# Graph convolutions with rings of eight strips and four gathered pairs in place of four strips and two pairs

## The chip, the cores and the metric

The kernel runs on one core of a Trainium2 chip. The metric is the device time of one execution in microseconds (us). Five engines work side by side and meet only through semaphores: PE (TensorE, matrix products), DVE (VectorE), ACT (ScalarE), POOL (GpSimd, which here issues the gathers) and SP (SyncE, which here issues the plain loads and stores).

## The reference

Two blocks follow each other over 50,000 nodes with 128 features and 25,000 edges. The first is a relational graph network of two layers; the second, the one that the change touches, is a pair of graph convolutions. In short:

```python
edge_index = jnp.stack([src, dst])
x = _layernorm(x + _L0_gnn_ref(edge_index, edge_type_9, x, ...), axis=-1)
x = _layernorm(x + _L1_gnn_ref(x, edge_index, W1, b1, W2, b2), axis=-1)

def _gcn_conv(x, src, dst, W, b):
    n = x.shape[0]
    deg = jax.ops.segment_sum(jnp.ones_like(dst, dtype=x.dtype), dst, num_segments=n)
    dinv = jnp.where(deg > 0, jax.lax.rsqrt(deg), 0.0)
    norm = dinv[src] * dinv[dst]
    h = x @ W
    msg = h[src] * norm[:, None]
    return jax.ops.segment_sum(msg, dst, num_segments=n) + b
```

Every node has a loop edge to itself. Both convolutions end in a relu; the second is followed by the addition of its block's input (the residual) and a layer norm.

## The kernel before

The program sorts the edges into slots, computes scales, runs two relational layers (names with `r_` in the trace, some 800 to 2420 us) and then the two convolutions, `k1` and `k2` (both `k_` in the trace). The change touches only `convolution`. `k1` (2426 to 2860 us) gathers from `x1` and writes `hs`; `k2` (2861 to 3363 us) gathers from `hs`, adds the residual `x1`, normalizes and writes the output. A barrier of all engines stands ahead of each stage. The trace names `x1` `dram_x` and `hs` `dram_hs`.

The 50,000 nodes are cut into 131 strips of 384 nodes. For each strip, in `k2`:

- POOL gathers edge source rows with indirect DMAs, 64 KB each. Two strips share five gathers (two for each strip, one split between both), into `xg` (L3007). POOL's code is written out for all 66 pairs; it has no loop. From the third pair on it waits until the strips that used the same buffers have been closed by PE.
- SP loads the strip's own rows (`xin`, L2964), degree rows (`c27`, L2968) and residual rows (`xres`, L2971), and stores the result (L2363). The step of strip j waits for PE to close j and issues the load of `xin` for j + 4; then it waits for the result of j - 2, stores it, and issues `c27` and `xres` for j + 2, in this order. So `xres` of a strip is asked for after the result of the strip four before it, whose buffer it takes, has been written.
- DVE builds selection matrices from indices (`sel`, L3049; `selp`, L3047, once for two strips), splits gathered rows into 16-bit pieces (`xh` L3061, `x2` L3063, shown as k_x), then for earlier strips finishes the norm (`rs` L3085, `shift` L3087) and adds the residual, with the statistics (`z` L3071, L3074, L3079).
- PE multiplies pieces by selections into `ps_h` (L3206, L3209), adds the strip's own rows (L3214, which closes the strip) and, one strip later, multiplies by the weights (L3188, L3193).
- ACT scales the residual rows into `xr` (L3125), copies `ps_h` to `ht` (L3121), writes the normalized result of strip j - 2 (L3156) and takes the square root for j - 1 (L3146), in this order in each step.

`k1` is the same without residual, norm and `selp`; its middle tile is split into pieces too.

All buffers over strips are rings of `QUAD` = 4; `xg`, `xh`, `x2`, `sel` and `selp` are rings of two pairs. On SP, DVE, ACT and PE, `each_strip_of` (L2387 to L2398) writes out the first four strips, makes a loop over four strips at a time (30 turns for 131 strips), and writes out the last seven. Buffer numbers are constants only because the loop body spans a whole ring. The order on each engine is the order of the code; nothing reorders it. A loop's turn ends in a register addition and a compare-and-branch (shown at L2394).

Of the kernel before, what the change touches and what calls it, by code (L numbers as in the profile page):

```python
# [21 lines left out]
BF16 = mybir.dt.bfloat16  # L22
# [2321 lines left out]

QUAD = 4
WR = 2 * TILES + 2 * BL
WG = 3 * BL
# [40 lines left out]

def each_strip_of(eng, sh, do):

    quads = (sh.NS - QUAD) // QUAD
    for q in range(QUAD):
        do(q, q, 0)
    with eng.Fori(1, quads) as quad:  # L2394
        for q in range(QUAD):
            do(quad * QUAD + q, q, quad)
    for j in range(quads * QUAD, sh.NS):
        do(j, j % QUAD, j // QUAD)  # L2398

# [504 lines left out]
def convolution(nc, sh, name, last, gathered, residual, to, l, dram, res):  # L2904
# [9 lines left out]
    with ExitStack() as ctx:  # L2914
# [12 lines left out]

        xg = t("xg", [P, 2, TILES, D])
        xh = t("xh", [P, 2, TILES, D])
        x2 = t("x2", [P, 2, TILES, D], BF16)  # L2930
        sel = t("sel", [P, 2, TILES, NSLOT], BF16)
        selp = t("selp", [P, 2, NSLOT])
        xin = t("xin", [P, QUAD, NSLOT])
        c27 = t("c27", [9 * BL, QUAD, P], BF16)
# [15 lines left out]
        consts, gate = sem("consts"), sem("gate")  # L2950
        own_in, c9_in, res_in, st_out = (sems_of(n_, QUAD) for n_ in ("own_in", "c9_in", "res_in", "st_out"))
        land = [res["landed"][name][2 * k:2 * k + 2] for k in range(3)]
        rest_sb, split_sb = sem("rest_sb"), sem("split_sb")
# [6 lines left out]
        with nc.Block() as block:  # L2960
            @block.sync
            def _(sp):
                def load_own(j, q):
                    sp.dma_start(xin[:, q, :], rows_of(gathered, j)).then_inc(own_in[q], 16)  # L2964

                def load_c9(j, q):
                    r = dram["rows16"][1].rearrange("r (s b p) -> s b r p", b=BL, p=P)
                    sp.dma_start(c27[:, q, :], r[bass.ds(j, 1), :, :, :].rearrange("o b r p -> (o b) r p")).then_inc(c9_in[q], 16)  # L2968

                def load_res(j, q):  # L2970
                    sp.dma_start(xres[:, q, :], rows_of(residual, j)).then_inc(res_in[q], 16)  # L2971

                for j in range(QUAD):
                    load_own(j, j)
                    load_c9(j, j)
                    if last:
                        load_res(j, j)
                def step(j, q, quad):
                    whole = not isinstance(j, int)
                    sp.wait_ge(closed, j + 1)  # L2980
                    sp.sem_inc(carried, 1)
                    if whole or j + QUAD < NS:
                        load_own(j + QUAD, q)
                    if whole or j >= 2:
                        k, qk = j - 2, (q - 2) % QUAD
# [8 lines left out]
                each_strip_of(sp, sh, step)  # L2994
                for k in (NS - 2, NS - 1):
                    sp.wait_ge(out_sb, k + 3)
                    sp.sem_inc(carried, 1)
                    move_rows(sp, sh, to, outb[:, k % QUAD, :], k, True, st_out[k % QUAD])
                for k in range(NS - QUAD, NS):
                    sp.wait_ge(st_out[k % QUAD], 16 * (k // QUAD + 1) + tail_extra(sh, to, k))  # L3000

            @block.gpsimd
            def _(pool):
                G = nc.gpsimd

                def gather(i, c, done):
                    G.indirect_dma_start(xg[:, i % 2, c, :], None, gathered[0:sh.N, :],  # L3007
                                         bass.IndirectOffsetOnAxis(ap=gi[:, i, c:c + 1], axis=0)).then_inc(done, 16)

                for i in range(PAIRS):  # L3010
                    s, j = i % 2, 2 * i
                    if i >= 2:
                        pool.wait_ge(closed, j - 3)
                        pool.sem_inc(gate, 1)
                    gather(i, 0, land[0][s])
                    gather(i, 1, land[0][s])
                    if i >= 2:
                        pool.wait_ge(closed, j - 2)
                        pool.sem_inc(gate, 1)
# [6 lines left out]
            def _(v):  # L3026
# [11 lines left out]
                def selections(j, q, quad):  # L3038

                    s, whole = q // 2, not isinstance(j, int)  # L3040
                    if q % 2 == 0:
                        if whole or j >= QUAD:
                            v.wait_ge(closed, j - 2)
                    words = at_of(gi, j // 2 if isinstance(j, int) else quad * 2 + s)
                    at = lambda c: words[:, TILES + c:TILES + c + 1].bitcast(FP32)
# [47 lines left out]
                def step(j, q, quad):  # L3093
                    whole = not isinstance(j, int)
                    if whole or j + 1 < NS:
                        selections(j + 1, (q + 1) % QUAD, quad if q < QUAD - 1 else quad + 1)
                        pieces(j + 1, (q + 1) % QUAD, quad if q < QUAD - 1 else quad + 1)
                    if last and (whole or j >= 2):
                        norm(j - 2, (q - 2) % QUAD)
                    if last and (whole or j >= 1):  # L3100
                        out(j - 1, (q - 1) % QUAD, quad if q else quad - 1)

                each_strip_of(v, sh, step)
                if last:
                    norm(NS - 2, (NS - 2) % QUAD)
                    out(NS - 1, (NS - 1) % QUAD, (NS - 1) // QUAD)
                    norm(NS - 1, (NS - 1) % QUAD)

            @block.scalar
            def _(act):  # L3110
# [18 lines left out]
                def rows_out(j, q, quad):  # L3129
                    act.wait_ge(o_ps, j + 1)  # L3130
                    if not isinstance(j, int) or j >= QUAD:
                        act.wait_ge(st_out[q], quad * 16)
# [17 lines left out]
                def normalize(j, q, quad):  # L3150
                    h = q % 2
                    act.wait_ge(shift_sb, j + 1)
                    if not isinstance(j, int) or j >= QUAD:
                        act.wait_ge(st_out[q], quad * 16)
# [5 lines left out]
                def step(j, q, quad):  # L3160
# [4 lines left out]
                    if not last and (whole or j >= 1):  # L3165
                        rows_out(j - 1, (q - 1) % QUAD, quad if q else quad - 1)
                    if last and (whole or j >= 2):
                        normalize(j - 2, (q - 2) % QUAD, quad if q >= 2 else quad - 1)
                    if last and (whole or j >= 1):
                        deviation(j - 1, (q - 1) % QUAD)  # L3170

                each_strip_of(act, sh, step)
                k = NS - 1
                if not last:
                    rows_out(k, k % QUAD, k // QUAD)
                else:
                    normalize(k - 1, (k - 1) % QUAD, (k - 1) // QUAD)
                    deviation(k, k % QUAD)
                    normalize(k, k % QUAD, k // QUAD)

            @block.tensor
            def _(pe):
# [13 lines left out]
                def step(j, q, quad):  # L3196
# [13 lines left out]
                    if whole or j >= 1:  # L3210
                        bias(j - 1, (q - 1) % QUAD, quad if q else quad - 1)
                    pe.wait_ge(own_in[q], quad * 16 + 16)
# [4 lines left out]
                    if whole or j >= 1:  # L3217
                        out(j - 1, (q - 1) % QUAD)

                each_strip_of(pe, sh, step)  # L3220
                bias(NS - 1, (NS - 1) % QUAD, (NS - 1) // QUAD)
                out(NS - 1, (NS - 1) % QUAD)
        clear(nc, sems)


def program(nc, x, src, dst, edge_type, w0, b0, w1, b1, w2, b2, xt, out, dram):
    sh = Shapes(x.shape[0], src.shape[0])
    ns = Slots(x.shape[0], src.shape[0])
    assert sh.NST % 2 == 0 and sh.N % NB == 0 and sh.NST >= 10 and ns.NS % 2 == 1 and ns.NS >= 3 * QUAD
    with ExitStack() as ctx:  # L3230
# [32 lines left out]
        with nc.Else():  # L3263
# [5 lines left out]
                        "b9": t("n_b9", [9, 2, D], BF16), "b27": t("n_b27", [9 * BL, 2, BL, D], BF16)})  # L3269
            for stage, count in (("c", 1), ("r1", 2 * QUAD + 2), ("r2", 2 * QUAD + 2), ("k1", 6), ("k2", 6)):  # L3270
                new["landed"][stage] = [ctx.enter_context(nc.semaphore(f"{stage}_landed{k}")) for k in range(count)]
# [49 lines left out]
```

## Time and profile before

| what | us |
|---|---|
| median of 3 runs (lowest, highest) | 3382.39 (3381.53, 3382.99) |
| profiled execution, its own time | 3366.22 |
| span of its trace, first to last instruction | 3363.0 |
| stage `k1`, first gather to first gather of `k2` | 2426.2 to 2861.4 |
| stage `k2`, first gather to the end | 2861.4 to 3363.0 |

The profiled execution took 16.2 us less than the median of the timed runs. All instruction times below are of that one execution, in us from the start of its span. A row of waits says which engine stood idle ahead of which line, and what released it; "issue" means that nothing which the profile shows was waited for.

### The profile page before, as it was taken

How to read it: one execution, taken by the hardware profiler on the slowest of the kernel's cores; microseconds unless marked ns; L12 is line 12 of the kernel's file. 1: busy time of each engine (PE TensorE's matmuls, PEld its weight loads, DVE VectorE, ACT ScalarE, POOL GpSimd, SP SyncE). 2: the span in 40 equal slices, each digit the busy share in tenths (PEclk: the TensorE clock that was granted, in tenths of full speed). 3: DMA queues.
4: the chain of work that ended last, by engine and by line, in shares of the span. 5: the costliest groups of instructions: out<-in, count | busy, mean ns of one | idle time of the engine just before them, and what ended most of it. 6: DMA issues, size and time to landing. Idle time of an engine off the chain costs nothing. (4 is left out here: it accounts for less than half of the span.)

```text
span 3363.0 us, 90775 instructions
## 1 busy us (share of the span) xinstructions
PE 2950.8 (88%) x27040; PEld 1847.2 (55%) x27068; DVE 2591.9 (77%) x7869; ACT 1801.0 (54%) x5112; POOL 2044.5 (61%) x2081
## 2 busy tenths in 40 slices
PE   4684849939999999996999999999799999899997
PEld 4573638825555555553555555555355555455554
DVE  4647979948888888884999999999655554799987
ACT  3250004415555555553777777777533333688887
POOL 0077730037777777774776666766377776666664
PEclk9996975659999999997999999999899999899999
DMA  0000020026666676763555554555366665677776
GB/s 16 1 3 2 2 86 22 3 63 177 187 189 187 185 185 186 185 187 102 150 147 146 147 145 144 145 147 147 97 175 176 175 177 162 181 213 210 213 204 165
DMA packets 342363, 456.79 MB, mean 136 GB/s; under 512 B 83868, under 2 KB 311893, under 8 KB 341717
## 3 DMA queue, kind: packets, MB, share of 16 engines
q1 hardware_dynamic: 276405, 333.18, 31.6%
q0 software_dynamic: 65824, 121.94, 17.3%
q8 instruction: 70, 1.15, 0.1%
q14 instruction: 64, 0.52, 0.1%
HBM read 317.78 MB, written 136.92 MB: 135 GB/s over the span
## 5 line engine op out<-in xcount | busy, mean ns | idle before, releaser
L2837 PE MATMUL r_ps_h<-r_sel,r_y 128*128 128x384 bf16 x2620 | 731.7, 329 | 27.3 <-DVE r_y L2618 25.4
L2727 ACT ACTIVATE r_y<-r_yt,n_rw 128x128 f32<-128x128 f32 (+1 forms) x1310 | 440.1, 392 | 442.0 <-DVE r_yt L2596 270.6
L2550 POOL DMA_INDIRECT r_xg<-dram_h,n_idx x524 | 506.3, 966 | 221.6 <-issue 218.9
L2550 POOL DMA_INDIRECT r_xg<-in_x,n_idx x524 | 518.6, 990 | 175.6 <-issue 164.4
L2837 PEld LDWEIGHTS r_ps_h<-r_sel,r_y 128*128 128x128 bf16 x2620 | 256.2, 98 | 360.0 <-DVE r_y L2618 171.3
L2837 PE MATMUL r_ps_h<-r_sel,r_yr 128*128 128x384 bf16 x1310 | 428.3, 327 | 0.0
L3007 POOL DMA_INDIRECT k_xg<-dram_hs,n_gi x328 | 313.4, 956 | 180.6 <-issue 88.6
L2610 DVE TENSOR_SCALAR r_sel<-n_iota,n_rw 128x384 bf16<-128x384 f16 x1310 | 407.2, 360 | 0.2 <-issue 0.2
L3007 POOL DMA_INDIRECT k_xg<-dram_x,n_gi x328 | 320.2, 976 | 140.7 <-issue 94.8
L1555 POOL DMA_INDIRECT dram_slots<-b_recs,b_rowi x196 | 214.9, 1096 | 225.4 <-DVEq L1679 163.3
L2616 DVE TENSOR_TENSOR r_yr<-r_y 128x384 f32<-128x384 f32 (+1 forms) x524 | 252.2, 481 | 48.1 <-ACT r_y L2727 25.7
L3206 PE MATMUL k_ps_h<-k_sel,k_xg 128*128 128x384 bf16 (+1 forms) x655 | 216.2, 330 | 81.5 <-DVE k_x L3063 79.2
L3061 DVE TENSOR_TENSOR k_xh<-k_xg 128x256 f32<-128x256 f32 (+1 forms) x262 | 118.8, 453 | 212.0 <-DMA k_xg<-dram_x,n_gi 204.7
L3121 ACT ACTIVATE k_ht<-k_ps_h 128x384 f32<-128x384 f32 x262 | 125.8, 480 | 283.8 <-PE k_ps_o L3193 258.0
L2618 DVE TENSOR_TENSOR r_y<-r_yr 128x384 bf16<-128x384 f32 (+1 forms) x524 | 257.5, 491 | 18.1
L2278 ACT ACTIVATE d_hot_t<-d_ps_t 128x1024 bf16<-128x1024 bf16 x88 | 80.5, 968 | 333.9 <-PE d_ps_t L2307 333.9
L2596 DVE TENSOR_TENSOR r_yt<-r_ps_y,n_bt 128x384 f32<-128x384 f32 x262 | 146.0, 557 | 136.7 <-PE r_ps_y L2816 127.4
L2816 PE MATMUL r_ps_y<-n_wall,r_ta 128*32 128x128 f32 x5280 | 225.6, 279 | 0.7 <-ACT r_ta L2715 0.7
L3193 PE MATMUL k_ps_o<-n_w_k,k_ht 128*128 128x128 f32 x1572 | 220.5, 277 | 3.9 <-ACT k_ht L3121 3.9
L3206 PE MATMUL k_ps_h<-k_sel,k_xh 128*128 128x384 bf16 (+1 forms) x655 | 215.1, 328 | 0.0
L3206 PE MATMUL k_ps_h<-k_sel,k_x 128*128 128x384 bf16 (+1 forms) x655 | 215.1, 328 | 0.0
L3193 PEld LDWEIGHTS k_ps_o<-n_w_k,k_ht 128*128 128x128 f32 x1572 | 197.4, 193 | 5.3 <-ACT k_ht L3121 5.1
(382 smaller groups left out, 6427.6 us busy)
## 6 DMA issues: line engine op xcount, KB each, us to landing
r_xin<-in_xt SPq DMA_DIRECT2D x131, 192.0 KB, 2.5
r_cb<-dram_crow SPq DMA_DIRECT2D x131, 192.0 KB
dram_h1t<-r_hc SPq DMA_DIRECT2D x131, 192.0 KB
dram_h<-r_outb SPq DMA_DIRECT2D x131, 192.0 KB
r_xin<-dram_h1t SPq DMA_DIRECT2D x131, 192.0 KB, 2.4
dram_x<-r_outb SPq DMA_DIRECT2D x131, 192.0 KB
k_xin<-dram_x SPq DMA_DIRECT2D x131, 192.0 KB, 2.9
dram_hs<-k_outb SPq DMA_DIRECT2D x131, 192.0 KB
```

What stands on the lines that cost most here:

```text
L1555: G.indirect_dma_start(dram["slots"], bass.IndirectOffsetOnAxis(ap=rowi[:, c:c + 1], axis=0), recs[:, c, :], None).then_inc(scattered, 16)
L2550: G.indirect_dma_start(to_, None, gathered[0:sh.N, :], bass.IndirectOffsetOnAxis(ap=at, axis=0)) \
L2596: return V.tensor_tensor(out[:, 0:3, :], ps_y[:, 0, 0:3 * P].rearrange("p (c d) -> p c d", c=3), bt[:, 0:3, :], ALU.add)
L2610: V.tensor_scalar(sel[:, q % 2, c, :], iota16[:, :], at_of(rw, j)[:, c:c + 1], None, ALU.is_equal)
L2616: V.tensor_tensor(yr[:, h, tiles, :], y[:, q, tiles, :], upper(y[:, q, tiles, :]), ALU.subtract).then_inc(rest_of, 1)
L2618: V.tensor_tensor(y2[:, h, tiles, :], yr[:, h, tiles, :], upper(yr[:, h, tiles, :]), ALU.subtract).then_inc(done, 1)
L2727: ins = C.activation(y[0:n, q, c, :], yt[0:n, q % 2, c, :], ACT.Copy, scale=at_of(rw, j)[0:n, TILES + c:TILES + c + 1])
L2816: ins = M.matmul(out[k * CAP:(k + 1) * CAP, :], x[:, k * CAP:(k + 1) * CAP], wall[:, first_group + k, :], start=True, stop=True)
L2837: ins = M.matmul(acc, piece, sel[:, h, c, :], start=False, stop=c == last_tile and k == 2)
L3007: G.indirect_dma_start(xg[:, i % 2, c, :], None, gathered[0:sh.N, :], bass.IndirectOffsetOnAxis(ap=gi[:, i, c:c + 1], axis=0)).then_inc(do ...
L3193: ins = M.matmul(ps_o[:, q % 2, b * D:(b + 1) * D], ht[:, b * P:(b + 1) * P], w[:, :], start=False, stop=b == BL - 1)
L3206: M.matmul(acc, piece, sel[part, s, c, :], start=c == 3 * h and k == 0, stop=False)
```

## The change

A second ring size, `OCT = 8`, is used by the convolutions; the relational layers keep 4. `each_strip_of` gets the ring as an argument. In `convolution` the rings over strips get eight entries and the rings over pairs four; the loops of SP, DVE, ACT and PE span eight strips (eight written out, 14 turns, eleven written out). The gathers wait for strips that lie eight back in place of four, the loads of SP run eight strips ahead, and eight strips' loads are issued at the start of each stage.

```diff
-def each_strip_of(eng, sh, do):
+def each_strip_of(eng, sh, do, ring=QUAD):
-    quads = (sh.NS - QUAD) // QUAD
+    quads = (sh.NS - ring) // ring
...
-        xg = t("xg", [P, 2, TILES, D])
+        xg = t("xg", [P, OCT // 2, TILES, D])
...
-        outb = t("outb", [P, QUAD, NSLOT])
+        outb = t("outb", [P, OCT, NSLOT])
         if last:
-            xres = t("xres", [P, QUAD, NSLOT])
+            xres = t("xres", [P, OCT, NSLOT])
...
-                for j in range(QUAD):
+                for j in range(OCT):
                     load_own(j, j)
                     load_c9(j, j)
                     if last:
...
                     sp.wait_ge(closed, j + 1)
                     sp.sem_inc(carried, 1)
-                    if whole or j + QUAD < NS:
-                        load_own(j + QUAD, q)
+                    if whole or j + OCT < NS:
+                        load_own(j + OCT, q)
...
-                        if whole or k + QUAD < NS:
-                            load_c9(k + QUAD, qk)
+                        if whole or k + OCT < NS:
+                            load_c9(k + OCT, qk)
                             if last:
-                                load_res(k + QUAD, qk)
+                                load_res(k + OCT, qk)
...
                 for i in range(PAIRS):
-                    s, j = i % 2, 2 * i
-                    if i >= 2:
-                        pool.wait_ge(closed, j - 3)
+                    s, j = i % (OCT // 2), 2 * i
+                    if i >= OCT // 2:
+                        pool.wait_ge(closed, j - OCT + 1)
...
-                        if whole or j >= QUAD:
-                            v.wait_ge(closed, j - 2)
+                        if whole or j >= OCT:
+                            v.wait_ge(closed, j - OCT + 2)
```

The remaining lines of the diff put `OCT` for `QUAD` in indices, waits on `st_out` and semaphore counts.

On DVE in `k2`, around the end of a loop's turn, before:

```order
L3087 SCALAR_TENSOR_TENSOR k_shift<-k_mv,k_rs 128x3
L3071 SCALAR_TENSOR_TENSOR k_z<-k_ps_o,k_xr 128x384
L3074 BN_STATS k_stats<-k_z 128x6 x3
L3079 BN_AGGR k_mv<-k_stats 128x2 x3
L2394 REGISTER_ALU
L2394 COMPARE_AND_BRANCH
```

In the changed kernel, the same place on DVE, after the fourth strip of a turn:

```order
L3088 SCALAR_TENSOR_TENSOR k_shift<-k_mv,k_rs 128x3
L3072 SCALAR_TENSOR_TENSOR k_z<-k_ps_o,k_xr 128x384
L3075 BN_STATS k_stats<-k_z 128x6 x3
L3080 BN_AGGR k_mv<-k_stats 128x2 x3
L3050 ISA
L3050 TENSOR_SCALAR k_sel<-n_iota,n_gi 128x384
```

The branch there is gone; it stands only after the eighth strip. From the loop's head to its branch the order lists 74 DVE instructions before and 144 now. The longest such body of DVE in the kernel, that of the second relational layer, has 111 in both kernels. On PE the body of `k2` goes from 65 products and register instructions to 125; the one of the second relational layer has 183.

On SP at the start of `k2`, the last loads ahead of the steps and the first steps, before (three more groups of `k_xin`, `k_c` and `k_xres` stand ahead):

```order
L2964 DMA k_xin<-dram_hs 128x384
L2968 DMA k_c<-dram_rows 27x1x128
L2971 DMA k_xres<-dram_x 128x384
L2964 DMA k_xin<-dram_hs 128x384 x3
L2363 DMA out<-k_outb 128x384
```

In the changed kernel seven such groups stand ahead of these rows:

```order
L2965 DMA k_xin<-dram_hs 128x384
L2969 DMA k_c<-dram_rows 27x1x128
L2972 DMA k_xres<-dram_x 128x384
L2965 DMA k_xin<-dram_hs 128x384 x3
L2364 DMA out<-k_outb 128x384
```

So twelve more loads are issued ahead of SP's first step, and the order within a step is as it was.

## Rows read from the trace of the kernel before

**Rows 1.** The page: span, and each engine's busy time, share and instructions.

```profile
span 3363.0 us, 90775 instructions
PE 2950.8 (88%) x27040; PEld 1847.2 (55%) x27068; DVE 2591.9 (77%) x7869; ACT 1801.0 (54%) x5112; POOL 2044.5 (61%) x2081
```

**Rows 2.** Gathers of stage `k1`, one line's instructions and the idle time before them.

```profile
L3007 POOL DMA_INDIRECT k_xg<-dram_x,n_gi x324: 940/944/1277, 2426.2 to 2839.9; - x162
...
  issue: 93.6, 307
...
  PE k_ps_h L3214: 4.9, 16
...
DMA to landing us min/median/max: 2.8/3.4/3.8
```

**Rows 3.** Busy time in two stretches of `k2`: PE, PEld, DVE, ACT, POOL, PEclk, DMA share, GB/s.

```profile
2870.00:2880.00 10.00, 10.00 (x30) 5.06 (x29) 3.51 (x11) 1.85 (x5) 6.27 (x8) 0.50 0.40 95
...
3000.00:3050.00 50.00, 46.94 (x252) 26.94 (x252) 45.34 (x187) 44.17 (x140) 33.33 (x36) 1.00 0.71 211
```

**Rows 4.** Waits in `k2`, 2908 to 3217, of DVE, of ACT and of PE.

```profile
DVE k_sel L3049 <- issue: 6.3, 21, 0.3
...
ACT k_xr L3125 <- DMA k_xres<-dram_x: 13.0, 30, 1.0
...
PE k_ps_h L3206 <- DVE k_x L3063: 17.9, 63, 0.4
```

**Rows 5.** Waits in `k2`, 3217 to 3348, of DVE and of ACT.

```profile
DVE k_rs L3085 <- ACT k_sd L3146: 7.6, 15, 1.3
...
ACT k_xr L3125 <- DMA k_xres<-dram_x: 21.3, 25, 2.1
```

**Rows 6.** Timeline of DVE in `k2`: start, us, line, operation, idle time before.

```profile
2908.46 0.56 DVE L3071 SCALAR_TENSOR_TENSOR k_z<-k_ps_o,k_xr 128x384 f32<-128x384 f32 x1
...
3001.72 0.56 DVE L3071 SCALAR_TENSOR_TENSOR k_z<-k_ps_o,k_xr 128x384 f32<-128x384 f32 x1
...
3003.74 0.57 DVE L3049 TENSOR_SCALAR k_sel<-n_iota,n_gi 128x384 bf16<-128x384 f16 x2 [0.30 <-issue]
...
3005.39 0.54 DVE L3071 SCALAR_TENSOR_TENSOR k_z<-k_ps_o,k_xr 128x384 f32<-128x384 f32 x1
...
3007.03 0.62 DVE L3047 TENSOR_SCALAR k_selp<-n_iota,n_gi 128x384 f32<-128x384 f32 x1
...
3009.22 0.56 DVE L3071 SCALAR_TENSOR_TENSOR k_z<-k_ps_o,k_xr 128x384 f32<-128x384 f32 x1
...
3012.49 0.56 DVE L3071 SCALAR_TENSOR_TENSOR k_z<-k_ps_o,k_xr 128x384 f32<-128x384 f32 x1
...
3014.14 0.42 DVE L3047 TENSOR_SCALAR k_selp<-n_iota,n_gi 128x384 f32<-128x384 f32 x1
...
3016.10 0.56 DVE L3071 SCALAR_TENSOR_TENSOR k_z<-k_ps_o,k_xr 128x384 f32<-128x384 f32 x1
...
3217.38 0.56 DVE L3071 SCALAR_TENSOR_TENSOR k_z<-k_ps_o,k_xr 128x384 f32<-128x384 f32 x1
...
3347.37 0.56 DVE L3071 SCALAR_TENSOR_TENSOR k_z<-k_ps_o,k_xr 128x384 f32<-128x384 f32 x1 [0.33 <-issue]
```

**Rows 7.** The chain that ended last, in order of time: start, us, what.

```profile
3199.29 3.23 DMA k_xres<-dram_x
...
3347.32 3.35 DMA k_xres<-dram_x
```

**Rows 8.** Timeline at both ends of `k2`: DVE and PE early, ACT at the last strip.

```profile
2872.99 0.43 DVE L3063 TENSOR_TENSOR k_x<-k_xh 128x256 bf16<-128x256 f32 x1
...
2878.65 0.53 PE L3206 MATMUL k_ps_h<-k_sel,k_xg 128*128 128x384 bf16 x1
...
3350.70 0.98 ACT L3125 ACTIVATE k_xr<-k_xres,n_gs 128x128 f32<-128x128 f32 x3 [0.91 <-DMA k_xres<-dram_x]
```

**Rows 9.** The page's DMA queues: the instruction queue of the engines other than PE.

```profile
q14 instruction: 64, 0.52, 0.1%
```

More of the change, by code:

```diff
@@ L2345 @@
 QUAD = 4
+OCT = 8
 WR = 2 * TILES + 2 * BL
@@ L2386, in at_of @@
     return a[:, i, :] if isinstance(i, int) else a[:, bass.ds(i, 1), :].rearrange("p i c -> p (i c)")
-def each_strip_of(eng, sh, do):
-    quads = (sh.NS - QUAD) // QUAD
-    for q in range(QUAD):
+def each_strip_of(eng, sh, do, ring=QUAD):
+    quads = (sh.NS - ring) // ring
+    for q in range(ring):
         do(q, q, 0)
     with eng.Fori(1, quads) as quad:
[L2395 to L2398, printed above, removed]
+        for q in range(ring):
+            do(quad * ring + q, q, quad)
+    for j in range(quads * ring, sh.NS):
+        do(j, j % ring, j // ring)
 def relational(nc, sh, name, last, gathered, own, residual, to, l, dram, res):
@@ L2926, in sems_of @@
             return [sem(f"{n_}{k}") for k in range(count)]
-        xg = t("xg", [P, 2, TILES, D])
[L2929 to L2934, printed above, removed]
+        xg = t("xg", [P, OCT // 2, TILES, D])
+        xh = t("xh", [P, OCT // 2, TILES, D])
+        x2 = t("x2", [P, OCT // 2, TILES, D], BF16)
+        sel = t("sel", [P, OCT // 2, TILES, NSLOT], BF16)
+        selp = t("selp", [P, OCT // 2, NSLOT])
+        xin = t("xin", [P, OCT, NSLOT])
+        c27 = t("c27", [9 * BL, OCT, P], BF16)
         ht = t("ht", [D, NSLOT])
-        outb = t("outb", [P, QUAD, NSLOT])
+        outb = t("outb", [P, OCT, NSLOT])
         if last:
-            xres = t("xres", [P, QUAD, NSLOT])
+            xres = t("xres", [P, OCT, NSLOT])
             xr = t("xr", [P, 2, NSLOT])
@@ L2950, in convolution @@
         consts, gate = sem("consts"), sem("gate")
-        own_in, c9_in, res_in, st_out = (sems_of(n_, QUAD) for n_ in ("own_in", "c9_in", "res_in", "st_out"))
-        land = [res["landed"][name][2 * k:2 * k + 2] for k in range(3)]
+        own_in, c9_in, res_in, st_out = (sems_of(n_, OCT) for n_ in ("own_in", "c9_in", "res_in", "st_out"))
+        land = [res["landed"][name][OCT // 2 * k:OCT // 2 * (k + 1)] for k in range(3)]
         rest_sb, split_sb = sem("rest_sb"), sem("split_sb")
@@ L2997, in _ @@
                     sp.sem_inc(carried, 1)
-                    move_rows(sp, sh, to, outb[:, k % QUAD, :], k, True, st_out[k % QUAD])
-                for k in range(NS - QUAD, NS):
-                    sp.wait_ge(st_out[k % QUAD], 16 * (k // QUAD + 1) + tail_extra(sh, to, k))
+                    move_rows(sp, sh, to, outb[:, k % OCT, :], k, True, st_out[k % OCT])
+                for k in range(NS - OCT, NS):
+                    sp.wait_ge(st_out[k % OCT], 16 * (k // OCT + 1) + tail_extra(sh, to, k))
             @block.gpsimd
@@ L3095, in step @@
                     if whole or j + 1 < NS:
-                        selections(j + 1, (q + 1) % QUAD, quad if q < QUAD - 1 else quad + 1)
-                        pieces(j + 1, (q + 1) % QUAD, quad if q < QUAD - 1 else quad + 1)
+                        selections(j + 1, (q + 1) % OCT, quad if q < OCT - 1 else quad + 1)
+                        pieces(j + 1, (q + 1) % OCT, quad if q < OCT - 1 else quad + 1)
                     if last and (whole or j >= 2):
-                        norm(j - 2, (q - 2) % QUAD)
+                        norm(j - 2, (q - 2) % OCT)
                     if last and (whole or j >= 1):
-                        out(j - 1, (q - 1) % QUAD, quad if q else quad - 1)
-                each_strip_of(v, sh, step)
+                        out(j - 1, (q - 1) % OCT, quad if q else quad - 1)
+                each_strip_of(v, sh, step, OCT)
                 if last:
-                    norm(NS - 2, (NS - 2) % QUAD)
-                    out(NS - 1, (NS - 1) % QUAD, (NS - 1) // QUAD)
-                    norm(NS - 1, (NS - 1) % QUAD)
+                    norm(NS - 2, (NS - 2) % OCT)
+                    out(NS - 1, (NS - 1) % OCT, (NS - 1) // OCT)
+                    norm(NS - 1, (NS - 1) % OCT)
             @block.scalar
@@ L3130, in rows_out @@
                     act.wait_ge(o_ps, j + 1)
-                    if not isinstance(j, int) or j >= QUAD:
+                    if not isinstance(j, int) or j >= OCT:
                         act.wait_ge(st_out[q], quad * 16)
@@ L3152, in normalize @@
                     act.wait_ge(shift_sb, j + 1)
-                    if not isinstance(j, int) or j >= QUAD:
+                    if not isinstance(j, int) or j >= OCT:
                         act.wait_ge(st_out[q], quad * 16)
@@ L3165, in step @@
                     if not last and (whole or j >= 1):
-                        rows_out(j - 1, (q - 1) % QUAD, quad if q else quad - 1)
+                        rows_out(j - 1, (q - 1) % OCT, quad if q else quad - 1)
                     if last and (whole or j >= 2):
-                        normalize(j - 2, (q - 2) % QUAD, quad if q >= 2 else quad - 1)
+                        normalize(j - 2, (q - 2) % OCT, quad if q >= 2 else quad - 1)
                     if last and (whole or j >= 1):
-                        deviation(j - 1, (q - 1) % QUAD)
-                each_strip_of(act, sh, step)
+                        deviation(j - 1, (q - 1) % OCT)
+                each_strip_of(act, sh, step, OCT)
                 k = NS - 1
                 if not last:
-                    rows_out(k, k % QUAD, k // QUAD)
+                    rows_out(k, k % OCT, k // OCT)
                 else:
-                    normalize(k - 1, (k - 1) % QUAD, (k - 1) // QUAD)
-                    deviation(k, k % QUAD)
-                    normalize(k, k % QUAD, k // QUAD)
+                    normalize(k - 1, (k - 1) % OCT, (k - 1) // OCT)
+                    deviation(k, k % OCT)
+                    normalize(k, k % OCT, k // OCT)
             @block.tensor
@@ L3210, in step @@
                     if whole or j >= 1:
-                        bias(j - 1, (q - 1) % QUAD, quad if q else quad - 1)
+                        bias(j - 1, (q - 1) % OCT, quad if q else quad - 1)
                     pe.wait_ge(own_in[q], quad * 16 + 16)
@@ L3217, in step @@
                     if whole or j >= 1:
[L3218 to L3222, printed above, removed]
+                        out(j - 1, (q - 1) % OCT)
+                each_strip_of(pe, sh, step, OCT)
+                bias(NS - 1, (NS - 1) % OCT, (NS - 1) // OCT)
+                out(NS - 1, (NS - 1) % OCT)
         clear(nc, sems)
@@ L3228, in program @@
     ns = Slots(x.shape[0], src.shape[0])
-    assert sh.NST % 2 == 0 and sh.N % NB == 0 and sh.NST >= 10 and ns.NS % 2 == 1 and ns.NS >= 3 * QUAD
+    assert sh.NST % 2 == 0 and sh.N % NB == 0 and sh.NST >= 10 and ns.NS % 2 == 1 and ns.NS >= 3 * OCT
     with ExitStack() as ctx:
@@ L3269, in program @@
                         "b9": t("n_b9", [9, 2, D], BF16), "b27": t("n_b27", [9 * BL, 2, BL, D], BF16)})
-            for stage, count in (("c", 1), ("r1", 2 * QUAD + 2), ("r2", 2 * QUAD + 2), ("k1", 6), ("k2", 6)):
+            for stage, count in (("c", 1), ("r1", 2 * QUAD + 2), ("r2", 2 * QUAD + 2), ("k1", 3 * OCT // 2), ("k2", 3 * OCT // 2)):
                 new["landed"][stage] = [ctx.enter_context(nc.semaphore(f"{stage}_landed{k}")) for k in range(count)]
```

12 lines of the change are left out of this document (6 added, 6 removed).

## The prediction

> **What bounds the kernel now.** The page's busy shares come first [rows 1]: PE 88%, DVE 77%, POOL 61%. They are averages over stages with different limits, so the two stages that the change touches have to be read by themselves.
>
> In `k1` the question is whether POOL ever waits, since the rings let it run further ahead. It does not. Its 324 gathers up to 2839.9 follow each other at (2839.9 - 2426.2) / 323 = 1.28 us, a median gather of 0.94 and the 0.30 that stands before every one of them as "issue" (93.6 / 307). The 16 times in which PE is named as releaser also cost 4.9 / 16 = 0.31 each, the same gap, so that nothing was waited for [rows 2]. A pair of strips therefore lasts as long as POOL needs for its five gathers, 6.4 us, and `k1` runs at POOL's pace from first to last.
>
> In `k2` the waits are read by engine, in two stretches. From 2908 to 3217 DVE waits for nobody: its only idle times over 0.15 us are 21 of 0.30, one in each turn of the loop [rows 4]. PE waits for DVE 63 times, 17.9 us. ACT waits for the residual rows 30 times, 13.0 us, but that does not reach DVE. So DVE sets the pace: from `z` to `z` it is (3217.38 - 2908.46) / 86 = 3.592 us a strip [rows 6]. Nothing in that stretch is short of a buffer. From 3217 on it is otherwise: DVE waits 7.6 us for ACT's square root, ACT waits 21.3 us in 25 waits for `xres` [rows 5], and the chain that ended last goes through the `xres` transfer 18 times from 3199.29 on; the first takes 3.23 and the last 3.35 us [rows 7]. There the ring is a ring indeed: result of strip k written, store issued, `c27` and `xres` of k + 4 issued, landed, scaled by ACT, and only then ACT goes on. A strip takes (3347.37 - 3217.38) / 34 = 3.823 us there [rows 6].
>
> **Part 1: more gathered pairs.** In `k1` this gives POOL room that it never asked for, and the last gather issues at the same time: 0. The loops' turns there fall on engines that wait for gathers anyway: 0. If the cover were gone (gathers faster), it would be the turns of DVE, 0.30 each. In `k2` POOL waits, but nobody waits for it after the first strips (no wait of DVE for a gather in rows 4 and 5): 0.
>
> **Part 2: the residual ring.** `xres` is asked for eight strips ahead, four strips or 14 us earlier than now, against a transfer of some 3.3 us [rows 7]. ACT's waits for it vanish, with them DVE's waits for ACT. What is late next is DVE's own work at 3.592. Gain at best 34 x (3.823 - 3.592) = 7.9 us. The lower bound is 0, if the late stretch is slow for another reason that shows as late `xres`; the chain speaks against that, and I take 7.9. In the last strip ACT waits 0.91 for `xres` [rows 8] on the path to the end: 0.9 more.
>
> **Part 3: fewer turns.** The loop goes from 30 turns to 14, so 16 turns lose their branch. The idle time of DVE before the first instruction behind a branch, 0.30, is on the path, since DVE sets the pace: 16 x 0.30 = 4.8 us. It may cost more than its own length. The four strips of one turn are 3.67 (with the branch), 3.83, 3.27 and 3.61 long [rows 6] (starts 3001.72, 3005.39, 3009.22, 3012.49, 3016.10). Odd strips: 3.67 against 3.27, 0.40. Even strips: 3.83 against 3.61, 0.22, nearly all of it `selp`, which takes 0.62 in the strip after the branch and 0.42 in the other. POOL gathers at both, and is set going by PE's closes; the 0.30 moves DVE against it. So a turn may cost 0.40 + 0.22 = 0.62, and 16 turns 9.9 us. But what `selp` escapes, the `sel` behind it may catch, when DVE comes earlier. I take 0.5, nearer to the 0.62 of the strips than to the bare 0.30: 8.0 us.
>
> One rule of the Trainium skill speaks against this part. The row first: the instruction queue of the engines other than PE carried 64 packets and 0.52 MB in the whole execution [rows 9], about 8 KB each. Three of these engines make 30 turns in each of four stages (two relational layers, two convolutions), 360 turns in all, so that at most a few of them can have fetched code again. The longest DVE body behind that has 111 instructions (the second relational layer); the new one of `k2` has 144. The Trainium skill, page "Runtime: NRT & Kernel Launch", section "Instruction fetch mechanics", says that a taken branch whose target is not in the current window of two pages forces a fetch before execution can go on. By it, with the page's 64 bytes an instruction, a body of 144 no longer fits into one 8 KB block and may lie over three, which before no body could; the sum would then be the rival below. By the rows alone, more code than was ever looped over is neither shown to be free nor to cost. The body of PE also doubles, but PE's bodies in the relational layers are longer still.
>
> **Part 4: the bursts.** SP issues eight groups ahead of its first step. In `k2` that is twelve more transfers at once, eight of them of 192 KB, beside the gathers of the second and third pair. At that time PE runs at half its clock and is busy without a break [rows 3]; the pieces of the third strip were ready at 2873.4 and PE took them at 2878.65 [rows 8], 5.2 us of cover. SP's first step comes later, with nothing queued in it that a strip of the first ring needs. Bounds 0 and +2: 0 by that cover, and above it no more than half a gather's landing of 3.4 [rows 2], since a transfer of the burst and a gather share the DMA engines. Straight code is longer too (19 strips in place of 11), with a few short stops where new code comes in. Together I take +1.
>
> **Sum.** 7.9 + 0.9 + 8.0 - 1.0 = 15.8 us less. The profiled execution would be 3366.2 - 15.8 = 3350.4. It lay 16.2 below the median of the timed runs; I take that as an offset that stays, which gives 3382.4 - 15.8 = 3366.6, say 3367, 0.46% faster.
>
> Could PE become the bound first? It waits for DVE 17.9 us in 86 strips, 0.21 a strip [rows 4], so it could follow down to about 3.38. The new pace of DVE is 3.592 less 16 x 0.5 / 120 = 3.53 on the average, and 3.44 between turns (half of 3.27 + 3.61). PE is just below it. DMA share is 0.71 at 211 GB/s in `k2` [rows 3]; the change moves the same bytes at a rate 2% higher.
>
> **Rivals.**
>
> A. Only half of it. The turns give the bare 0.30 (4.8 us), and the late stretch keeps half of its excess, because slower transfers hold up something else there too (the store, or the gathers). 4.8 + 4.0 - 1 = 7.8, 3375. For it: before 3217 ACT waits for `xres` as well, and DVE does not mind. Against: the chain names no other transfer. Worth 0.13.
>
> B. Buffers do nothing and the turns little: only the 4.8, less the bursts: 3379, within 0.2%. It would need a late stretch that is slow in DVE itself; but what DVE waits for there beside its turns, 7.6 us, is ACT [rows 5]. That the change doesn't do what it says is this case too. Worth 0.09.
>
> C. Slower: code is fetched again in each turn. The place is the jump from the end of the eighth strip to the loop's head, on DVE or ACT in `k2`. The price is a transfer from memory, for which the nearest rows are the gathers, 2.8 at least and 3.4 in the median from issue to landing [rows 2]. 14 x 3.4 = 48 us, less the 15.8: +32, 3414; with 2.8, 3406. In `k1` it would be hidden by DVE's waits for gathers. It decides for the worse from 15.8 / 14 = 1.1 us a turn. For it: no loop this long was run by these engines. Against: bodies of up to 111 instructions on three engines went through 360 turns with 64 packets in all [rows 9], and 144 is not much longer. Worth 0.08. (By the page's 64 bytes, a body of 111 lies over two blocks nearly always, and since a third would be fetched ahead, the trace speaks for a store of more than two.)
>
> D. More of it: each turn costs 0.62 and PE can follow; 9.9 + 7.9 + 1.7 (the whole last wait chain) is 19.5, 3363. I count it to the forecast.
>
> **How the numbers follow.** The forecast with D has 0.70: 3362 to 3371. A 0.13, B 0.09, C 0.08. The range from 3360 to 3379 takes in A and B and leaves out C and some misses on either side, the offset of 16.2 us among them. A measurement of this kernel can tell about 0.2%, 6.8 us, from no change: faster means under 3375.6. That is the forecast and half of A with a margin for wrong offsets, 0.78; B and the other part of A 0.13; C and unforeseen 0.09.
>
> **What would show it.** In the profile after: (1) `k1` as long as before within 2 us, gathers 1.28 apart. (2) No wait of ACT for `xres` behind the first strips, and none of DVE for the square root before the last ones. (3) 14 idle times of 0.30 before `sel` in `k2`, `z` to `z` some 3.44 between turns, 3.45 to 3.53 from strip 8 to 128, without a slow end. (4) `k2` about 16 us shorter. A packet count of the instruction queue well above 64, or DVE idle for over 1 us once in eight strips, would show rival C. If `z` to `z` stays at 3.59 with no waits, the price of a turn was wrong.

## The result, and the profile after

The changed kernel takes 3353.49 us in the median of 4 runs (3350.69 to 3354.09), beside 3381.96 for the kernel before in the same session (3379.65 to 3382.99). The ratio is 0.9914, 95% interval 0.9901 to 0.9926: 28.5 us less, not 15.8, and 6.5 us under the lower end of the range. The direction was right and the size wrong.

The page of the changed kernel, first the span and the busy times, as in [rows 1], then the two instruction queues (packets, MB, share), of which the second is that of [rows 9]:

```profile
span 3352.3 us, 90179 instructions
...
PE 2945.3 (88%) x27040; PEld 1846.9 (55%) x27068; DVE 2587.2 (77%) x7869; ACT 1804.7 (54%) x5112; POOL 2053.7 (61%) x2081
...
q8 instruction: 74, 1.21, 0.2%
q14 instruction: 69, 0.57, 0.1%
```

The busy times are those of before within 0.5%: the same work, packed closer. The profiled execution took 3354.09, where that of before took 3366.22. Between these two the difference is 12.1, close to the 15.8 that was summed. But before's profiled execution lay 16 us under its own median, and after's lies 0.6 above its own, the highest of its four. So the first thing to see is that more than half of the gain is not between the two profiles at all.

The gathers of `k1` and `k2`, one line's instructions with the start of the first and the last, as in [rows 2]:

```profile
L3008 POOL DMA_INDIRECT k_xg<-dram_x,n_gi x328: 940/944/1297, 2426.7 to 2848.2; - x164
L3008 POOL DMA_INDIRECT k_xg<-dram_hs,n_gi x328: 938/944/1704, 2865.6 to 3315.5; - x164
```

In before these two rows run from 2426.2 to 2845.0 and from 2861.4 to 3339.1. `k1` is 2.7 longer (421.5 against 418.8), and from its last gather to the first of `k2` it is 17.4 in place of 16.4.

Waits in `k2`, 2908 to 3330, of ACT, of DVE and of PE, as in [rows 4] and [rows 5]:

```profile
ACT k_sd L3147 <- DVE k_mv L3080: 41.2, 112, 0.8
ACT k_xr L3126 <- issue: 3.3, 13, 0.3
...
DVE k_sel L3050 <- issue: 4.6, 13, 0.4
DVE k_mv L3080 <- DVE k_stats L3075: 1.2, 8, 0.2
...
PE k_ps_h L3207 <- DVE k_x L3064: 23.5, 71, 0.6
```

No wait for `xres` is left. ACT and PE both wait for DVE now. DVE itself waits for no other engine: it stands idle at the jumps of its loop, 13 of 0.35, and 1.2 us in all behind its own `stats`. DVE's timeline shows the pace, `z` to `z`, over one turn of the loop, as in [rows 6]:

```profile
2911.93 0.56 DVE L3072 SCALAR_TENSOR_TENSOR k_z<-k_ps_o,k_xr 128x384 f32<-128x384 f32 x1
...
3042.84 0.56 DVE L3072 SCALAR_TENSOR_TENSOR k_z<-k_ps_o,k_xr 128x384 f32<-128x384 f32 x1
3044.49 0.42 DVE L3048 TENSOR_SCALAR k_selp<-n_iota,n_gi 128x384 f32<-128x384 f32 x1
...
3046.46 0.56 DVE L3072 SCALAR_TENSOR_TENSOR k_z<-k_ps_o,k_xr 128x384 f32<-128x384 f32 x1
...
3048.58 0.61 DVE L3050 TENSOR_SCALAR k_sel<-n_iota,n_gi 128x384 bf16<-128x384 f16 x2 [0.35 <-issue]
...
3050.22 0.56 DVE L3072 SCALAR_TENSOR_TENSOR k_z<-k_ps_o,k_xr 128x384 f32<-128x384 f32 x1
...
3216.62 0.56 DVE L3072 SCALAR_TENSOR_TENSOR k_z<-k_ps_o,k_xr 128x384 f32<-128x384 f32 x1
...
3336.38 0.56 DVE L3072 SCALAR_TENSOR_TENSOR k_z<-k_ps_o,k_xr 128x384 f32<-128x384 f32 x1
```

From strip 8 to 94 it is (3216.62 - 2911.93) / 86 = 3.543 us a strip, and from there to strip 128 (3336.38 - 3216.62) / 34 = 3.522: the slow end is gone. Strips 8 to 128 take 424.5 where they took 438.9.

The two profiles thus differ like this: `k1` and the passage to `k2` +3.7 (gathers 2.7 longer, the gap 1.0 longer), strips 8 to 128 -14.5, and all the rest together within 1 us. What was open is where the timed runs had lost the other 16 us, and which part of the change gave it back.

### The profile page after: what moved, and what is told of

The parts are those of the page before. It is cut to its first block and busy times, and to the rows that moved or that the text cites. A ratio compares the mean times of both kernels' runs of the same rounds, so it can differ in the third digit from the quotient of the medians.

```text
span 3352.3 us, 90179 instructions
## 1 busy us (share of the span) xinstructions
PE 2945.3 (88%) x27040; PEld 1846.9 (55%) x27068; DVE 2587.2 (77%) x7869; ACT 1804.7 (54%) x5112; POOL 2053.7 (61%) x2081
## 5 line engine op out<-in xcount | busy, mean ns | idle before, releaser
L2617 DVE TENSOR_TENSOR r_yr<-r_y 128x384 f32<-128x384 f32 (+1 forms) x524 | 252.5, 482 | 47.1 <-ACT r_y L2728 25.4
```

What stands on the lines that cost most here:

```text
L2617: V.tensor_tensor(yr[:, h, tiles, :], y[:, q, tiles, :], upper(y[:, q, tiles, :]), ALU.subtract).then_inc(rest_of, 1)
```

## Experiments

Theory R (ring): in most executions of the kernel before, `xres` is late through all of `k2`. Its four buffers form a closed loop: the store of strip k is issued on SP, then the load of `c27`, then `xres` of k + 4; it lands, ACT scales it, and only behind that ACT comes to the later results. The profiled execution happened to run free of it until 3217, so that the offset of 16.2 would be this stall. Rival T (turns): the gain is the fewer turns of the loop, dearer than 0.5 each. Rival P (pairs): it is the further look-ahead of gathers and selections. Theory O, in the expectations, is the case against R: the offset has nothing to do with `xres`, or the loops bring the whole gain. All kernels below are compared with the kernel before, timed among them.

**The kernel before, profiled again.** No edit.

> The kernel before, unchanged, for a second profile. The timed gain of the change is 28.5 us, but the two profiled executions differ by 12.1, and before's own profiled execution lay 16 us below its timed runs. Theory R (the ring of the residual rows stalls to a varying degree): this profile, if it takes more than 3366, has its extra time in k2, with more and longer waits of ACT for xres that start earlier than 3217; k1 and the relational layers stay within 1 us. Theory O (the offset has nothing to do with xres): the extra time lies elsewhere, or the profiled execution is again some 16 us below the timed runs with the same 34 slow strips at the end.

Measured: 3383.03 (10 runs, 3379.9 to 3386.94), ratio 1.0 (0.9991 to 1.0009), and the profiled execution 3380.51, now one within the timed runs, 2.5 below their median. The rows above of after stand for comparison; these are the waits in `k2` of this execution, 2908 to 3340, of ACT and then of DVE:

```profile
ACT k_xr L3125 <- DMA k_xres<-dram_x: 59.8, 71, 2.6
ACT k_xr L3125 <- DVE k_z L3071: 25.2, 20, 1.8
...
DVE k_rs L3085 <- ACT k_sd L3146: 22.5, 38, 1.7
DVE k_sel L3049 <- issue: 8.4, 28, 0.3
```

In [rows 4] and [rows 5] the waits for `xres` were 34.3 us; here they are 59.8 and up to 2.6 long, and DVE waits for ACT 38 times, 22.5 us. The gathers of `k1` span 418.5, as before, so the extra time is in `k2`, as Theory R expected. A strip takes 3.823 us already from strip 8 to 94, the very value that the slow end of the first profile had. The chain of waits in the same stretch, by line:

```profile
by line: DMA k_xres<-dram_x 29.9%; issue 14.9%; ACT k_outb L3156 13.6%; SPq L2968 7.6%; ACT k_xr L3125 5.9%; SPq L2363 4.0%; DVE k_z L3071 3.8%; ACT k_ht L3121 3.5%; DVE k_stats L3074 3.2%; ACT k_sd L3146 2.0%; DVE k_mv L3079 1.5%; DVE k_xh
```

One link of the loop in the timeline, with SP's sequencer and ACT (start, us):

```profile
2908.16 0.36 SPq L2363 DMA_DIRECT2D out<-k_outb  x1
2908.72 0.76 SPq L2968 DMA_DIRECT2D k_c<-dram_rows  x1
...
2909.69 0.34 SPq L2971 DMA_DIRECT2D k_xres<-dram_x  x1
...
2911.08 0.99 ACT L3125 ACTIVATE k_xr<-k_xres,n_gs 128x128 f32<-128x128 f32 x3 [2.61 <-DMA k_xres<-dram_x]
...
2912.34 1.25 ACT L3156 ACTIVATE k_outb<-k_z,k_shift,k_rs 128x128 f32<-128x128 f32 x3
```

The load of `c27` (0.76 us of SP's sequencer) stands between the store and the load of `xres`; ACT stands idle 2.61 until an earlier `xres` has landed, and the next result comes only behind that. The two executions of one kernel thus differ by (3.815 - 3.657) x 120 = 19 us in strips 8 to 128 (457.9 against 438.9), and by 15.8 in span. The 3.815 is this execution's mean over the 120 strips. TensorE's clock is not behind it: the mean granted clock was 0.937 in the first profile and 0.950 in this slower one. Theory R holds for the offset.

**Loops of eight, all rings as before.** In this and the next two kernels each ring gets its own size, and the convolutions' loops a body of eight strips (`ring` is `OCT` there). The three sizes are 2, 4, 4 here; 2, 4, 8 in the second kernel; 4, 8, 4 in the third:

```
+OCT = 8
+PAIRS_RING = 2
+RING = 4
+RES_RING = 4
...
-def each_strip_of(eng, sh, do):
+def each_strip_of(eng, sh, do, ring=QUAD):
...
-        for q in range(QUAD):
-            do(quad * QUAD + q, q, quad)
+        for q in range(ring):
+            do(quad * ring + q, q, quad)
...
-            xres = t("xres", [P, QUAD, NSLOT])
+            xres = t("xres", [P, RES_RING, NSLOT])
```

> Only the loops are changed: they span eight strips (14 turns in place of 30), but all rings stay at four strips and two pairs. The prediction's part 3 says 8.0 us less (16 turns at 0.5): about 3374 timed by theory R, which leaves the stalls on xres in. If the bare 0.30 counts, 4.8 less, 3377. Theory O, if the loops are the cause of the whole gain: 3354.

Measured: 3381.07 (11 runs, 3375.31 to 3383.23), ratio 0.999 (0.9981 to 0.9999). Strips 3.791 us, with DVE waiting 27.1 us for ACT's square root. Some 8 us less were expected; as long as the ring holds the stage up, fewer turns are worth 2 us. Rival T falls.

**Loops of eight, only `xres` with eight buffers.**

> Loops over eight strips and a ring of eight for xres alone; gathers two pairs, own rows, degree rows and output four strips. Theory R: the whole gain of the change, 3353 or some 2 to 4 less, since 12 fewer semaphores a stage are cleared and less is issued at the start; no wait of ACT for xres in steady running. Theory O: like the run with the loops alone, 3370 or more.

Measured: 3355.3 (5 runs, 3350.2 to 3359.68), ratio 0.9917 (0.9905 to 0.993). Strips 3.540 and 3.522 us, as in the changed kernel. The waits of ACT in `k2`, 2908 to 3340:

```profile
ACT k_sd L3158 <- DVE k_mv L3091: 42.8, 116, 0.6
ACT k_xr L3137 <- issue: 2.5, 13, 0.2
```

Against the kernel above one size differs, and it is worth 3381.07 - 3355.30 = 25.8 us. This alone, with the loops of eight, gives all that the change gives.

**The whole change, but `xres` with four buffers.**

> The changed kernel with the ring of xres put back to four strips: four gathered pairs, eight strips of the other buffers, loops over eight. Theory R: as the run with the loops alone, about 3374, with the waits of ACT for xres back. A rival, that the gathered pairs or the other rings carry the gain of the timed runs: 3354.

Measured: 3381.82 (12 runs, 3375.46 to 3387.35), ratio 0.9996 (0.9984 to 1.0007). The waits of ACT, same stretch:

```profile
ACT k_xr L3137 <- DMA k_xres<-dram_x: 74.6, 87, 2.0
ACT k_xr L3137 <- DVE k_z L3083: 5.7, 5, 1.3
```

About 3374 was expected, since the turns' gain was counted in; it is hidden here too. The profiled execution, 3375.46, was the lowest of the twelve, so the others wait rather more. Rival P falls: while the `xres` ring holds the stage up, twice the pairs, pieces, selections, `xin`, `c27` and `outb` move nothing beyond the kernel with loops of eight alone (3381.07), and the kernel above, where the ring is out of the way, reached 3355.3 without them.

**Four buffers of `xres`, asked for earlier.** If it is the loop and not the number, breaking it elsewhere must do the same. `xres` of j + 4 may be loaded as soon as ACT has scaled that of j. So SP issues it behind `load_own`, in step j, and no longer behind the store in step j + 2:

```
                     if whole or j + QUAD < NS:
                         load_own(j + QUAD, q)
+                        if last:
+                            sp.wait_ge(xr_sb, j + 1)
+                            sp.sem_inc(carried, 1)
+                            load_res(j + QUAD, q)
...
                             load_c9(k + QUAD, qk)
-                            if last:
-                                load_res(k + QUAD, qk)
```

> The kernel before with one edit: SP asks for xres of strip j + 4 right behind the own rows, as soon as ACT has scaled xres of strip j, and not after the result of j has been stored. Rings of four, loops over four, no more memory. If what counts is when the load is asked for (some two strips, 7 us, earlier), the waits of ACT for xres go and DVE runs at 3.59 a strip: (3.815 - 3.592) x 120 = 27 less, about 3356. If the depth of a ring of eight is needed, it stays near 3375 to 3383.

Measured on another chip, as the next three kernels were, beside a before of 3374.88 (17 runs, 3359.22 to 3388.17): 3354.91 (6 runs, 3353.59 to 3355.44), ratio 0.9936 (0.9916 to 0.9956). The spread of before, 29 us, is 1.9 here: what varied from execution to execution has gone with the waits. Strips 3.594 and 3.585 us, the 3.592 of [rows 6] now from end to end. The only wait left on DVE with weight is the loop's, 28 of 0.3.

**The same with loops of eight.** The edit above, and `OCT = 8` with rings of 2, 4 and 4.

> As the run before, but with loops over eight strips (14 turns), rings still of four. With no stall in either, the difference between the two is the price of 16 turns alone: 6 to 8 less by the change in DVE's pace (3.592 to 3.54 over 120 strips is 6.2), so about 3349. If turns cost their bare 0.30, 4.8 less. With fewer semaphores to clear than the changed kernel it should be as fast as that or 2 us faster.

Measured: 3348.76 (6 runs, 3344.88 to 3352.06), ratio 0.992 (0.99 to 0.994). Beside the kernel above, on the same chip, 16 turns fewer are worth 3354.91 - 3348.76 = 6.2 us, and by the two profiles (3.591 - 3.534) x 120 = 6.8. That is 0.4 a turn. The 6.2 contains what longer loops cost in `k1`, whose gathers span 419.6 in place of 417.6, so for `k2` alone 0.4 is rather low.

**Only the order of two loads.** The kernel before, with `xres` issued ahead of `c27`; it shortens the loop by the 0.76 us that the load of `c27` takes SP's sequencer.

```
                         if whole or k + QUAD < NS:
-                            load_c9(k + QUAD, qk)
                             if last:
                                 load_res(k + QUAD, qk)
+                            load_c9(k + QUAD, qk)
```

> The kernel before with two loads exchanged: xres is issued ahead of the degree rows, so that it goes out about 0.8 us sooner, with all rings at four. This shortens the ring store, c27, xres, scaling by the 0.76 that the issue of c27 takes. If that ring sets the pace, a part of the 27 us comes back: 8 to 20 less, 3362 to 3375. If ring depth matters otherwise, 3383.

Measured: 3356.06 (6 runs, 3350.12 to 3358.04), ratio 0.9937 (0.9916 to 0.9958), 18.8 us less than before and within 1.2 of the kernel that takes `xres` out of the loop altogether. The waits of ACT in `k2`, 2908 to 3340:

```profile
ACT k_sd L3146 <- DVE k_mv L3079: 39.6, 87, 0.7
ACT k_xr L3125 <- issue: 5.7, 28, 0.2
ACT k_xr L3125 <- DMA k_xres<-dram_x: 1.2, 4, 0.4
```

59.8 us of waiting shrink to 1.2. The arithmetic fits: the loop spans four strips, 4 x 3.815 = 15.3 us where it holds the stage up, and DVE's own work needs 4 x 3.592 = 14.4. Shorter by 0.76 it is at 14.5, all but out of the way: 30 rounds x 0.76 = 22.8 us. The stage runs at 3.595 and 3.585 a strip, so the last 0.1 a round went too; why was not taken apart.

**Loops of sixteen.** The early `xres`, rings of 2, 4 and 4, and `OCT = 16`: DVE's body has 281 instructions, that of the changed kernel 144.

> As the run with early xres and loops over eight, but loops over sixteen strips: 6 turns, the loop's body on DVE 281 instructions by the order. If a turn costs about 0.4 to 0.5 however long its body is, 8 turns less are 3 to 4 us less: about 3346. If a body longer than the engine holds is fetched again (rival C), DVE stands idle for 1 to 4 us once in sixteen strips, the packets of the instruction queues go up by 6 times the blocks of a body, and it is no faster or slower by up to 20 us.

Measured: 3378.87 (12 runs, 3374.46 to 3386.99), ratio 1.0011 (0.9995 to 1.0027), 30 us more than with loops of eight. The instruction queue on the page, then the waits of DVE in `k2` (2908 to 3340), then its timeline around a turn:

```profile
q14 instruction: 106, 0.86, 0.1%
```

```profile
DVE k_sel L3062 <- issue: 16.7, 5, 4.0
DVE k_z L3085 <- PE k_ps_o L3207: 8.3, 10, 1.4
DVE k_z L3085 <- ACT k_outb L3170: 5.0, 3, 1.8
```

```profile
3113.92 0.56 DVE L3085 SCALAR_TENSOR_TENSOR k_z<-k_ps_o,k_xr 128x384 f32<-128x384 f32 x1
...
3119.61 0.55 DVE L3062 TENSOR_SCALAR k_sel<-n_iota,n_gi 128x384 bf16<-128x384 f16 x2 [3.97 <-issue]
3122.35 0.56 DVE L3085 SCALAR_TENSOR_TENSOR k_z<-k_ps_o,k_xr 128x384 f32<-128x384 f32 x1 [1.11 <-issue]
```

This is rival C, in a longer loop: 3.3 us of idle DVE a turn (16.7 / 5), up to 3.97, and another 1.11 before `z`. The two `z` lie 8.43 us apart, and behind each turn one strip or two take 4.3 to 5.0 us; the other strips are as they were, between 3.2 and 3.7. Strips 8 to 128 take 449.3 in place of 424.1, 5 us more for each of the five turns. Of the 106 packets not all are code fetched again: the changed kernel has 69, and both convolutions now write out 51 strips each in place of 27 (ahead of the loop, in its body and behind it). By the step from 64 packets to 69, which came with 15 and 27 strips each, that is about 10 of the 37 more (an estimate).

**`k1` in loops of four, `k2` in loops of eight, and of twelve.** The changed kernel's `k1` had become longer, and nothing in it asks for longer loops. So `OCT = 8 if last else 4`, and then 12 in place of 8 (DVE's body: 212 instructions, 8 turns), both with the early `xres` and rings of 2, 4 and 4.

> The run with early xres and loops over eight, but k1 has its loops over four again; only k2 spans eight. In k1 POOL sets the pace, so fewer turns give nothing there, while in all four profiles of longer loops its gathers took 0.8 to 3 us more over the stage than in the four of loops over four. Expected: k1 from first to last gather 418 to 419 in place of 419.6 to 421.5, k2 as in that run (3.534 a strip), about 3347. If k1's length has nothing to do with the loops, 3349.

> As the run before with loops over twelve strips in k2: 8 turns, a DVE body of 212 instructions by the order. It lies between 144, which ran without idle times over 0.7 us, and 281, where DVE stood idle 3.1 to 4.0 in each turn. If the code of 212 is held, 6 turns less give 2 to 3 us less than the run before. If not, idle times of 3 to 4 us and what follows them, some 8 us in each turn, and 30 or more slower.

Measured, beside a before of 3374.3 (11 runs, 3350.62 to 3378.21): 3342.61 (6 runs, 3342.06 to 3344.49), ratio 0.9915 (0.9891 to 0.9939), and 3341.73 (6 runs, 3340.31 to 3343.47), ratio 0.991 (0.9886 to 0.9934). The gathers of `k1` span 417.8 and 418.7, as expected. The first is 4 us faster than expected, which is open. The strips of the first take 3.524 us and those of the second 3.504. The page of the second has this queue:

```profile
q14 instruction: 73, 0.60, 0.1%
```

DVE stands idle at 7 jumps in `k2` of the second, 0.27 each. So 212 instructions are not fetched again in each turn, and 281 are. The two lie 0.9 apart, no more than one can tell. They have the lowest times of all kernels here, some 11 us under the changed kernel's 3353.5; that comparison crosses sessions, since they weren't timed side by side. Over before their ratio is no better than the changed kernel's, because before itself was faster in that session, down to 3350.62 in one run. They reach it with no more memory than the kernel before.

## Why the prediction was wrong in size

**Part 1, more pairs: right in `k2`, small miss in `k1`.** 0 was forecast and the whole change without the `xres` ring gives 0 (ratio 0.9996). In `k1`, though, every kernel with loops of eight has a span of the gathers of 419.6 to 421.5, and every one with loops of four 417.6 to 418.8. The bound of 2 us in "what would show it" (1) was passed by 0.7. The step "the loops' turns there fall on engines that wait for gathers anyway: 0" looked at fewer turns alone. Why longer loops cost POOL 1 to 3 us there stays open; in the mean a gather took 984 ns against 976.

**Part 2, the `xres` ring: right mechanism, and the step that failed.** It said "34 x (3.823 - 3.592) = 7.9 us", since "nothing in that stretch is short of a buffer". The price a strip was right, the count was not: in the second profile, whose time is that of the timed runs, the mean of all 120 strips is the slow pace. The second profile of before has (3.815 - 3.591) x 120 = 26.9, with 3.591 from the kernel whose only edit is the early `xres`; the runs say 25.8 in loops of eight and, in a session where before itself was faster, 20.0 in loops of four. The 0.9 us for the last strip didn't come either: from `z` of strip 128 to the end it is 15.9 in place of 15.6. Up to the last `z` it is 0.6 less (6.1 in place of 6.75), but from there to the end 9.8 in place of 8.9, and why is open.

**The offset, which is the same error again.** "It lay 16.2 below the median of the timed runs; I take that as an offset that stays." It was the missing part of the term above. An execution 0.4% faster than the fastest of the timed runs was not the execution to take sizes from without asking what could differ. The rows had the answer in them: ACT waited 30 times for `xres` up to 1.0 us in the good stretch, which was read as "does not reach DVE". With the order of two loads exchanged these waits shrink to 1.2 us, so they meant that the ring had no slack left. That the same kernel showed both paces in one execution said so as well.

**Part 3, the turns: right, about 0.4 in place of 0.5.** Forecast 8.0, measured 6.2 by the times and 6.8 by the profiles. The idle time at a turn is 0.35 in place of 0.30, and `selp` is 0.42 in most strips; the strips between turns take 3.33 and 3.62 in place of 3.27 and 3.61. And the term is only there when the ring is out of the way (2 us otherwise).

**Part 4, the bursts: not decided.** Forecast was a cost of 1. From the first gather of `k2` to `z` of strip 8 it is 46.3 (before: 47.1 and 44.0 in its two profiles), so no cost can be told from what it varies. Among the kernels with loops of eight it is 46.3 to 47.8 in the three with some ring of eight, and 43.3 to 43.7 in the three with rings of four (45.6 and 45.8 in loops of twelve and sixteen), so that up to 3 us are not excluded.

**The sum, put right.** The second profile of before and the profile after, stretch by stretch: to the first gather of `k2` 2861.8 and 2865.6, +3.8; from there to `z` of strip 8, 44.0 and 46.3, +2.4 (46.35 against 43.95), within what before itself varies; strips 8 to 128, 457.9 and 424.5, -33.4, of which the ring is 26.9 and the turns the rest, 6.5; the end +0.7. Together -26.5, against the 28.5 of the timed medians.

**The rivals.** A and B had the ring smaller than it was; none had it larger, which is the case that came. C was not there: 69 packets, and 0.35 us a turn. The limit lies somewhere between 212 and 281 instructions of DVE, and the rows had pointed the right way (360 turns with 64 packets). The loop of sixteen behaves as the Trainium skill states in "Runtime: NRT & Kernel Launch", section "Instruction fetch mechanics": a taken branch out of the current window of two pages forces a fetch. The page's own block is 256 instructions, which the prediction left out for the packets' 8 KB. By it two blocks would have held the 281, unless the body lay over three, so the size hardly agrees. By its 64 bytes an instruction 281 are 18 KB, more than two of the packets' 8 KB, and 144 and 212 are 9.2 and 13.6 KB, less than two. That fits blocks as large as a packet only if the 212 happened not to lie over three of them, which no run shows; the size of a block stays open. PE stayed just below DVE, as forecast: it waits 23.5 us for it in 71 waits.

## What to carry to other kernels

Before a term is sized from one profile, hold its execution against the timed runs: where they differ by more than the runs do among themselves, the difference may be a stall that comes and goes, as here, and the first place to look is an engine off the critical path that already waits for a transfer. A ring that is refilled behind its own result (store, then load, then the step that the next result needs) is a loop; compare its length with ring size times the pace, and shorten it first by the order of issues, which cost one swapped line here and gave 19 of the some 20 us of its session, before paying for buffers. And lengthen a loop's body only once nothing else holds the stage up, and not past what the instruction queue's packets show to be held.

## What the runs showed that was not expected

One kernel has two paces: the same program, on the same data, ran its strips at 3.592 for 310 us and then at 3.823, or at 3.82 from start to end. What lets it stay free of the ring for a while isn't known. Before's own runs lie anywhere from 3350.62 to 3394.62 over three sessions, the lowest as fast as the changed kernel; 7 of the 57 timed beside the experiments are under 3370, so executions that are mostly free of the stall do come up, now and then. A slower landing of `xres` is a candidate: between 2908 and 3340 the five longest pieces on the chain of before's second profile are all this transfer, 3.73 to 3.95 and one of 5.25 just where the steady strips begin. It isn't shown: behind 3199 both profiles run slow, and the pieces of both lie between 2.5 and 4.4. Three of the five:

```profile
2905.61 5.25 DMA k_xres<-dram_x
2922.33 3.95 DMA k_xres<-dram_x
3051.62 3.73 DMA k_xres<-dram_x
```

The jump of a loop leaves DVE idle 0.27 to 0.41 us on average, 0.30 in all kernels with loops of four and 0.28 to 0.41 in those of eight, with the same instructions in the strip (0.41 contains one jump of 0.67 beside twelve of 0.38); no run tells why.
